# Homes of their own for the first token tiles and for prepared weight tiles in an eight-core AdaLN kernel

**Trace summary.** One profiled execution on the slowest core, in us unless ns is written; L12 is line 12 of the kernel. 1 busy time (PEld: TensorE's weight loads), 2 busy tenths in 40 slices (PEclk: granted clock), 3 DMA queues, 4 the chain that ended last, 5 costly groups with the idle time before them and its releaser, 6 DMA issues.

```text
span 2122.5 us, 27429 instructions; the slowest of 8 cores (2108.5 to 2122.5 us)
## 1 busy us (share of the span) xinstructions
PE 1977.7 (93%) x9760; PEld 912.5 (43%) x9952; DVE 1523.2 (72%) x1127; ACT 1218.2 (57%) x1468; POOL 93.4 (4%) x139
## 2 busy tenths in 40 slices
PE   4675999998999999999999999999999999959997
PEld 2332445444444444444444444444444444424443
DVE  3405781688967896689768886888588948884872
ACT  4334544554676557654865587547665776433483
POOL 0010001000000000000000000000000000000000
PEclk9787999999999999999999999999999999979999
DMA  9695886385568765876488648854885578516676
GB/s 295 232 250 176 273 296 206 140 226 210 199 170 208 229 229 164 208 240 239 159 199 238 238 150 200 249 211 179 181 233 219 205 165 233 179 60 173 205 162 155
DMA packets 64292, 434.09 MB, mean 205 GB/s; under 512 B 7680, under 2 KB 7936, under 8 KB 14624
## 3 DMA queue, kind: packets, MB, share of 16 engines
q1 hardware_dynamic: 46512, 332.57, 46.4%
q0 software_dynamic: 17648, 99.76, 20.8%
HBM read 343.04 MB, written 89.26 MB: 204 GB/s over the span
## 4 chain that ended last, share of the span: by engine, by line
PE 82%; DMA 7%; DVE 5%; issue 3%; ACT 2%; DVEq 0%; SPq 0%; ACTq 0%; POOL 0%; POOLq 0%
PE z L540 16%; PE z L543 15%; PE z L538 15%; PE w L540 12%; PE w L543 11%; PE w L538 11%; DMA XR<-wmod 2%; DMA ws_d<-SQ 1%; DMA XA<-wint 1%; DMA SQ<-mr_d 1%; DMA ws_d<-SS 1%; DVE YB L761 1%; PE w L560 1%; DVE XA L842 1%; ACT OR L1131 1%
## 5 line engine op out<-in xcount | busy, mean ns | idle before, releaser
L538 PE MATMUL z<-OR,WR 128*128 128x512 bf16 x1593 | 612.7, 385 | 64.4 <-DVE OR L705 41.5
L540 PE MATMUL z<-OR,WR 128*128 128x512 bf16 x1663 | 639.9, 385 | 5.5 <-issue 2.5
L540 PE MATMUL w<-OR,WR 128*128 128x512 bf16 x1279 | 489.1, 382 | 4.8 <-issue 2.2
L538 PE MATMUL w<-OR,WR 128*128 128x512 bf16 x1217 | 465.8, 383 | 0.1
L543 PE MATMUL z<-OR,WR 128*128 128x512 bf16 x1630 | 427.3, 382 | 1.8
L543 PE MATMUL w<-OR,WR 128*128 128x512 bf16 x1258 | 326.7, 380 | 1.2
L538 PEld LDWEIGHTS z<-OR,WR 128*128 128x128 bf16 x1664 | 164.6, 99 | 270.3 <-issue 81.9
L543 PEld LDWEIGHTS z<-OR,WR 128*128 128x128 bf16 x1664 | 164.2, 99 | 201.2 <-issue 8.5
L540 PEld LDWEIGHTS z<-OR,WR 128*128 128x128 bf16 x1664 | 164.5, 99 | 197.4 <-issue 9.1
L705 DVE TENSOR_TENSOR OR<-YB,OR 128x2048 bf16<-128x2048 f32 x48 | 110.0, 2291 | 140.0 <-ACT OR L1131 140.0
L538 PEld LDWEIGHTS w<-OR,WR 128*128 128x128 bf16 x1280 | 126.2, 99 | 156.3 <-issue 10.7
(11 more groups left out here) (156 smaller groups left out, 2030.9 us busy)
## 6 DMA issues: line engine op xcount, KB each, us to landing
WR<-ws_d SPq DMA_DIRECT2D x168, 1024.0 KB, 6.6
SQ<-xt SPq DMA_DIRECT2D x32, 1024.0 KB, 7.1
XA<-x SPq DMA_DIRECT2D x32, 1024.0 KB, 13.8
out<-XC SPq DMA_DIRECT2D x28, 1024.0 KB, 10.4
out<-XC POOLq DMA_DIRECT2D x28, 1024.0 KB, 15.9
XC<-x POOLq DMA_DIRECT2D x21, 1024.0 KB, 11.6
XR<-wmod POOLq DMA_DIRECT2D x32, 512.0 KB, 9.5
SS<-mr_d POOLq DMA_DIRECT2D x14, 1024.0 KB, 5.7
```

Source lines behind the costliest of these rows:

```text
L538: te.matmul(ps[:], WR[:, wslot, 0, kk, c], OR[:, oslot, 0, kk, :], start=(first and kk == 0), stop=False, skip_group_check=True)
L540: te.matmul(ps[:], WR[:, wslot, 0, kk, c], OR[:, oslot, 1, kk, :], start=False, stop=False, skip_group_check=True)
```

**Old kernel.**

| | before |
|---|---|
| median of 3 runs | 2119.79 us |
| profiled execution, its own time and its span | 2124.45 us, 2122.5 us |
| spans of the 8 cores | 2108.5 to 2122.5 us |
| mean granted clock by core | 0.970 to 0.976 |
| TensorE (PE) busy | 1977.7 us, 93% |
| VectorE (DVE) busy | 1523.2 us, 72% |
| ScalarE (ACT) busy | 1218.2 us, 57% |
| HBM traffic | 432.3 MB, 204 GB/s over the span |

**Reference program.**

```python
mod = (silu(c) @ wmod).reshape(16, 6, 1, 1024)       # c 16x1024, wmod 1024x6144
sa, ca, ga, sb, cb, gb = (mod[:, i] for i in range(6))
ga, gb = [(2 * (g >= 0) - 1) * maximum(abs(g), 0.25) for g in (ga, gb)]
h = layernorm(x) * (1 + ca) + sa                     # x 16x4096x1024 float32
h = einsum('btd,ed->bte', h, w_in) + b_in
state = sigmoid(a) * state + b * h_t                 # a scan over the 4096 tokens
x = x + ga * (einsum('btd,ed->bte', y, w_out) + b_out)
h = layernorm(x) * (1 + cb) + sb
x = x + gb * tanh(h @ weight @ aux_weight1 @ aux_weight2 + bias)
```

**Patch.** For the opening, the four token tiles of the first chunk each get a tile of their own (three quarters of `XC` and half of `SQ`), and are loaded ahead of the projection's weight `win`; ScalarE sums them before it prepares weight tiles. The first seven prepared tiles go through five staging homes instead of two. Two raw weight tiles that were loaded twice are kept in their slots. The first two layer norms spread their statistics through ScalarE's DMA queue instead of GpSimd's. The token tiles of the second chunk come earlier, and its layer norm moves from the second main product into the plain products before it. At the last projection-in product (`n == NG - 4`) four `apply` steps move from before the scans into the product behind, and the last eviction and its scan alternate by 512 columns (`evict_scan`).

```diff
@@ -35,7 +35,9 @@
 SW = [0, 1, 2, 3, 3, 2, 1, 4, 5, 6, 7, 8, 8, 7, 6, 9]
 SO = [0, 1, 1, 0, 2, 3, 3, 2, 4, 5, 5, 4, 6, 7, 7, 6]
-R_SLOT = [0, 1, 2, 0, 1, 2, 1, 0, 2, 1]
+R_SLOT = [0, 1, 2, 1, 0, 2, 1, 0, 1, 2]
+R_COUNT = [1, 1, 1, 2, 1, 2, 3, 2, 4, 2]
 W_SLOT = [0, 1, 2, 0, 2, 1, 2, 0, 1, 0]
 O_SLOT = [0, 1, 2, 1, 1, 2, 0, 2]
...
@@ -160,8 +162,17 @@
         Z = [stp.enter_context(nc.psum_tensor(f"z{i}", [128, 512], F32)) for i in range(4)]
         W = [stp.enter_context(nc.psum_tensor(f"w{i}", [128, 512], F32)) for i in range(4)]
-        OST = [SS[:].rearrange("p a b c -> p (a b) c").bitcast(BF16),
-               SQ[:, 0].bitcast(BF16)]
+        SSV = SS[:].rearrange("p a b c -> p (a b) c")
+        OST = [SSV.bitcast(BF16), SQ[:, 0].bitcast(BF16), YB[:, 0].bitcast(BF16),
+               YB[:, 2].bitcast(BF16), YB[:, 1].bitcast(BF16)]
+        STG = [0, 1, 2, 3, 4, 0, 1] + [0, 1] * 7
+        XT = [SQ[:, 1], XC[:, 1], XC[:, 3], XC[:, 2], SQ[:, 1], SQ[:, 0], SSV, SQ[:, 1]]
+        XT_SEM = [1, 3, 4, 5, 1, 0, 2, 1]
+        for K_ in range(2, NCH):
+            XT += [SQ[:, 0], SQ[:, 1]] * 2
+            XT_SEM += [0, 1] * 2
         WU = [XR[:, 0:2, :].rearrange("p a (b c) -> p (a b) c", c=128),
               XR[:, 2:4, :].rearrange("p a (b c) -> p (a b) c", c=128),
               TT[:].rearrange("p a (b c) -> p (a b) c", c=128)]
...
@@ -294,12 +307,12 @@
         def sync_program(sy):
             def raw_load(j):
-                if j in (3, 4):
-                    sy.wait_ge(s_wlo, j - 2)
+                if j == 3:
+                    sy.wait_ge(s_wlo, 2)
                 elif j in (5, 6, 7):
                     sy.wait_ge(s_ev, ev_cnt(0, (EV22, EV12, EV11)[j - 5], 3))
-                elif j >= 8:
-                    sy.wait_ge(s_wlo, j - 2)
+                elif j == 8:
+                    sy.wait_ge(s_wlo, 7)
                 src = (a1_h if j < 5 else wt_h)[W_QUAD[j % 5]]
                 sy.dma_start(out=SV[:, R_SLOT[j]], in_=src).then_inc(s_rw[R_SLOT[j]], 16)
...
@@ -307,8 +320,8 @@
                 z = 7 * w + e
                 sy.wait_ge(s_plo, z + 1)
                 sy.dma_start(out=ws_d[w, PREP_O[e]].rearrange("p h k c -> p (h k c)"),
-                             in_=OST[z % 2].rearrange("p a c -> p (a c)")
-                             ).then_inc(s_po[z % 2], 16)
+                             in_=OST[STG[z]].rearrange("p a c -> p (a c)")
+                             ).then_inc(s_po[STG[z]], 16)
             def weight_load(q):
                 if q >= 7 * NG:
...
@@ -346,19 +357,19 @@
             def xt_load(K, b, h):
                 L = 4 * K + 2 * b + h
-                if K < 2:
-                    if L:
-                        sy.wait_ge(s_tk, 4 * L)
-                    if L == 4:
-                        sy.wait_ge(s_ap, 4)
-                else:
+                if L == 4:
+                    sy.wait_ge(s_ap, 4)
+                elif L in (5, 6):
+                    stored(sy, 13)
+                elif L == 7:
+                    sy.wait_ge(s_tk, 20)
+                elif K >= 2:
                     sy.wait_ge(s_tk, 4 * (L - 1))
                     sy.wait_ge(s_su, 4 * (K - 1))
-                    sy.wait_ge(s_po[1], 16 * 10)
-                u = xt_buf(K, h)
-                sy.dma_start(out=SQ[:, u].rearrange("p a c -> p (a c)"),
+                    stored(sy, 20)
+                sy.dma_start(out=XT[L].rearrange("p a c -> p (a c)"),
                              in_=xt_h[K, b, :, 2 * h:2 * h + 2].rearrange("p i c -> p (i c)")
-                             ).then_inc(s_xt[u], 16)
+                             ).then_inc(s_xt[XT_SEM[L]], 16)
             def store(k, i):
...
@@ -377,24 +388,19 @@
             sy.dma_start(out=YB[:, 1], in_=a2_h[1]).then_inc(s_yq[1], 16)
             sy.dma_start(out=YB[:, 3], in_=a2_h[3]).then_inc(s_yq[3], 16)
             raw_load(3)
-            xt_load(0, 0, 0)
+            for b in range(2):
+                for h in range(2):
+                    xt_load(0, b, h)
             for q in (0, 3, 2, 1):
                 sy.dma_start(out=XA[:, q], in_=win_h[q]).then_inc(s_xq[q], 16)
-            xt_load(0, 0, 1)
-            raw_load(4)
-            prep_out(0, 0)
-            prep_out(0, 1)
-            xt_load(0, 1, 0)
-            prep_out(0, 2)
-            prep_out(0, 3)
-            prep_out(0, 4)
-            xt_load(0, 1, 1)
-            prep_out(0, 5)
+            for e in range(6):
+                prep_out(0, e)
             sy.wait_ge(s_plo, 7)
             for q in (0, 1, 3, 2):
                 sy.dma_start(out=XA[:, q], in_=x_h[0, q]).then_inc(s_xq[q], 16)
             prep_out(0, 6)
             weight_load(0)
+            sy.wait_ge(s_c4, 16)
             sy.wait_ge(s_olo, 4)
             for q in (0, 3, 1, 2):
                 sy.dma_start(out=YB[:, q], in_=wout_h[q]).then_inc(s_yq[q], 16)
...
@@ -420,6 +426,10 @@
                         store(kp, 2)
                     if n == 0 and o == 4:
                         xt_load(1, 0, 0)
+                        xt_load(1, 0, 1)
+                        xt_load(1, 1, 0)
+                    if n == 0 and o == 6:
+                        xt_load(1, 1, 1)
                     if t == 1 and k >= 1 and k + 1 < NCH:
                         if o in (3, 4):
                             xt_load(k + 1, 0, o - 3)
...
@@ -745,6 +738,24 @@
                         ve.scalar_tensor_tensor(dst[:, q, m], ps[m][:], res_scale(n, i, m)[0],
                                                 sv[:, m], ALU.mult, ALU.add).then_inc(s_ev, 1)
+            def evict_scan(n):
+                k = SEQ[n][1]
+                q = RES_Q[3]
+                ve.wait_ge(s_scan, 4 * (k - 1) + 4)
+                for m in range(4):
+                    ve.wait_ge(s_mm, mm_cnt(n, 6, m))
+                    ve.wait_ge(s_cp, ev_cnt(n, CP1, m))
+                    ve.scalar_tensor_tensor(YB[:, q, m], W[m][:], res_scale(n, 3, m)[0],
+                                            SV[:, 0, m], ALU.mult, ALU.add).then_inc(s_ev, 1)
+                    ve.wait_ge(s_ev, ev_cnt(n, EV11, m))
+                    last = ve.tensor_tensor_scan(
+                        YB[:, q, m], avs[:, m:m + 1].broadcast_to([128, 512]),
+                        YB[:, q, m], CAR[:, q, m], ALU.mult, ALU.add)
+                mark(last)
+                settle()
+                ve.tensor_copy(CAR[:, q], YB[:, q, :, 511:512]).then_inc(s_scan, 1)
             def scan(n, i):
                 k = SEQ[n][1]
                 q = RES_Q[i]
...
@@ -834,7 +845,10 @@
                 q = APPLY_Q[i]
                 b = q % 2
                 if i == 0:
-                    ve.wait_ge(s_b4, 16 * (l + 1))
+                    if l < 2:
+                        ve.wait_ge(s_c4, 16 * (l + 1))
+                    else:
+                        ve.wait_ge(s_b4, 16 * (l - 1))
                 if of_x(l):
                     ve.wait_ge(s_xq[q], 16 * (chunk_of(l) + 2))
                 if not of_x(l):
...
@@ -874,11 +888,13 @@
             ve.tensor_tensor(bb[:], vecs[:, 1], vecs[:, 2], ALU.mult)
             w_lo(3)
             o_lo(2)
+            o_lo(3)
+            variance(0)
             prep_lo(0, 0)
             prep_lo(0, 1)
+            rstd(0)
             prep_s(0, 0)
             prep_lo(0, 2)
-            o_lo(3)
             prep_lo(0, 3)
             prep_s(0, 1)
             prep_s(0, 2)
...
@@ -906,6 +920,13 @@
                 le = ln_early(n)
                 ll = LN_LAST if k == NCH - 1 else 2 * k + 2
                 lp = ln_ahead(n - 1) if n else None
+                if n == NG - 4:
+                    le_ap = None
+                else:
+                    le_ap = le
+                if n == NG - 3:
+                    lp = ln_early(n - 1)
                 la = ln_ahead(n)
                 if n and not late_in:
...
@@ -967,35 +988,25 @@
                 lo(n, 5)
                 if lp is not None:
                     apply(lp, 3)
-                if n == 1:
-                    apply(le, 0)
-                    apply(le, 1)
                 if n == 0:
                     prep_lo(1, 6)
                 evict(n, EV22)
                 lo(n, 6)
-                if n == 1:
-                    apply(le, 2)
-                elif le is not None:
-                    apply(le, 0)
-                    apply(le, 1)
+                if le_ap is not None:
+                    apply(le_ap, 0)
+                    apply(le_ap, 1)
                 evict(n, EV12)
                 if nx:
-                    if n == 1 or le is None:
+                    if le_ap is None:
                         traw(n + 1, 0)
                         lo(n + 1, 0)
                     else:
-                        apply(le, 2)
+                        apply(le_ap, 2)
                         lo(n + 1, 0)
                         traw(n + 1, 0)
-                        apply(le, 3)
-                if n == 1:
-                    apply(le, 3)
```

(163 more changed lines are left out.)

1 line of the change is left out of this document (removed).

**After the run.** The kernel now needs 3.1% less time.

The changed kernel takes 2055.85 us (median of 4 runs, 2054.77 to 2064.56) against 2119.79 us, about 64 us less; the ratio is 0.9686 with an interval of 0.9632 to 0.9741. The forecast of 2078 us had the direction right and two thirds of the size. In some runs the cores of one die show a lower granted clock (0.82 to 0.90 instead of 0.97 or more) and take longer; the ratios leave such runs out, and where two of an experiment's four were of this kind, the two others are given instead of a median.

What follows compares the result with a forecast made beforehand. TensorE was taken to bound the kernel, busy 93% of the span. About 33 us from the opening and about 9 us near the end, together 42 us, gave 2119.8 - 42 = 2078 us, with a range of 2055 to 2101.

Steps and rivals of the forecast that it cites:

- The opening is where TensorE idles, and the rest is bound by it: TensorE is busy 93% of the span; from 50 to 200 us, where the change acts, it idles 57.8 us.
- Two waits for staging homes, 15.5 and 13.4 us on the chain: Opening: ScalarE and the modulation evictions queued behind stand before prepared tiles; five homes take most of this away.
- The broadcast of 22.8 us leaves the path: Opening: with all four token tiles summed early, the first statistics' broadcast can land while plain products still run.
- the 51.7 us of these three waits: Opening: chain time of the staging-home waits and the first statistics' broadcast together; about 33 us was expected back.
- the later weight: Opening: three more 1 MB tiles ahead of the projection's weight make its last quarter land about 10 us later.
- the tighter transfers: Opening: already busy transfers are packed tighter, so the wait for modulation weights grows; 8 us taken off.
- Two norm tiles leave the queue near the end, 9 us: Near the end, TensorE waits 22.3 us; four VectorE passes of 2.3 us leave ahead of the last scans, about 9 us.

**Why the prediction was right in direction and too small.**

The change makes the kernel 64 us faster (2119.8 to 2055.9 us); 2078 us had been forecast, with a range down to 2055. The measured time lies 0.9 us inside the range's lower end. That the range holds it is luck: of the sum's terms one had the wrong cause, one was taken off in vain, one was too small and one was missing.

**The main cause** is the order in which ScalarE and GpSimd serve the opening, not the buffers that the change is named for. TensorE's early products and modulation steps wait for evictions on ScalarE, and the first main product waits for a broadcast of statistics. The change puts the eviction of the second pair of plain products (`g_evict(0, 1)`) ahead of the last three prepared tiles (108.3 to 74.8 us), and sends the statistics through ScalarE's queue instead of behind GpSimd's modulation loads, each of which waits for a step of TensorE. The first main product starts 46.8 us earlier. With the evictions alone put back the changed kernel took 2072.8 us, with the statistics alone put back 2072.5, with both 2082.3: 26 us of the 64, the largest part, and 30.8 of the 46.8. With the staging homes, the token tiles' homes and their early loads all undone, and these two orders kept but for one more prepared tile ahead of the eviction, it took 2063.8 us: 8 us.

Point by point:

- *The opening is where TensorE idles, and the rest is bound by it.* Right. It idled 57.8 us between 50 and 200 us and now 28.9, and over 1300 us in the middle the lead stays at 52 to 54 us.
- *Two waits for staging homes, 15.5 and 13.4 us on the chain, go with five homes.* Wrong in cause. With two homes put back ScalarE stood 22.0 us before them and the kernel took 2057.1 us, no longer than with five (2055.9 us, its runs from 2054.8 to 2064.6). The chain named the store because ScalarE's order had put TensorE's evictions behind it; what helps is to take the evictions out from behind. In the changed kernel ScalarE stands 18.1 us for the statistics' store in the same place, and with two homes that wait shrank as the other came back. Such a wait costs at most some 6 us there (without that store on ScalarE the step behind plain product 5 came at 115.8 instead of 121.4 us); what two homes would cost without it was not tried.
- *The broadcast of 22.8 us leaves the path.* Right in mechanism, wrong in what was priced. Its length was counted; what held it was its place behind modulation load 19 (issued at 151.35 us, with the square root taken at 127.8). Put back there in the changed kernel, the norm begins 20.3 us later and the kernel is 17 us slower.
- *18 us are taken off the 51.7 us of these three waits for the later weight and the tighter transfers.* Wrong: the opening gave 46.8 us, not 33. That 51.7 comes close is chance, since 28.9 us of it, the staging homes, were not what gave the gain. The 250 to 290 GB/s behind the later weight are not in the rows that the forecast cites, which show 214 to 257. With the weight ahead of three of the token tiles again the time did not improve, 2058.5 us, so its place costs nothing. TensorE's waits for modulation weights did grow, from 13.6 to 25.5 us in sum over the first 420 us, but inside the lead that is counted above.
- *Two norm tiles leave the queue near the end, 9 us.* Too small by 5. All four tiles leave VectorE's queue, 18.4 us at 4.6 each, where I counted the two behind the last but one eviction and not the two ahead of it. The wait went from 22.3 to 9.1 us, and the end alone in the kernel before gave a ratio of 0.9933, 14 us. Of the 18.4 us, 13.2 show: VectorE now comes early to the last but one eviction and waits 3.9 us for TensorE there.
- *Missing from the sum: the second chunk's norm.* It left the second main product, where VectorE carried four tiles of 4.6 us between operands that TensorE needs, for the plain products, where VectorE stands 19 and 22 us at a stretch with the norm put back. Put back, it gave the changed kernel a ratio of 0.9762 to the kernel before instead of 0.9686, from two runs and with intervals that overlap; its records from the fourth to the eighth main product lie 13 to 15 us behind. In the changed kernel the lead grows by 15 us (37.5 to 52.4) across the second main product and the one behind it.

Undone one group at a time these are 26 + 8 + about 15 + 14 = 63 us against 64 measured; that they add up so well is partly chance, since the delays act on one another (the evictions and the statistics cost 17 us each when put back alone, 26 together) and 8 us of lead were lost in between.

Open: in plain products 8 to 15 the lead shrinks from 45.5 to 37.5 us. It is not the norm that moved there: with it put back TensorE's last modulation step came at 334.4 us, without at 335.1. TensorE waits there 6.0 us for modulation weights in place of 1.9, and from the first copy for these products to the first operand of the second main product it takes 87.2 us at a granted clock of 0.94, where it took 80.6 at 0.98; what makes these loads late was not tried. Nor were the two raw weight tiles that are no longer loaded twice, the place of the second chunk's token tiles and statistics, or `evict_scan` apart from the norm tiles. Of the opening's 46.8 us, 16 stay with both orders put back; the named parts and the orders were not all undone at once.

Beside these numbers stands the Trainium skill, "PSUM — Partial Sum Buffer", section "Engine vs sequencer instructions": the queues of ScalarE, VectorE and GpSimd are strictly first in, first out. This case's traces agree: the eviction moved with its place in ScalarE's program, 74.8 us ahead of three prepared tiles, 104.2 us behind them. The Trainium skill, "DMA: Bandwidth & Descriptors", section "Issuing engines are not separate DMA queues", says that transfers started by different engines share the same 16 DMA engines, and that only issuing time is saved. On the first, neither queue was the faster one here: the 8 KB store of the statistics landed after 7.1 to 23.7 us through ScalarE's and after 7.3 to 18.2 us through GpSimd's. On the second, more was gained here than issuing time (0.78 us for the store on GpSimd, 0.40 us on ScalarE): the waits that stood ahead of the transfer on GpSimd went, and with them 17 us.

**What to carry to other kernels.**

A wait on the chain names what ended last, not what to remove: ask which instructions stand behind the waiting one in its engine's order, and whether they could go ahead; moving four evictions was worth 17 us here, 10 of them without the statistics' store on ScalarE, and three more staging homes nothing. A transfer that the next stage needs should not stand in a queue behind transfers that wait for the stage before it. Count all the work that a change takes out of an engine's queue ahead of the waiting operand, also the part ahead of the last eviction, and look for moves far from the stretch that the change is named for.

**What the runs showed of the hardware.**

The first store of statistics, 8 KB from 128 partitions into DRAM, landed after 7.1 to 23.7 us in the ten profiles. With the DMA engines 27% busy it took 7.1 us. With them busy throughout it took 7.3 us in the kernel before, 10.8 with two staging homes, 15.8 and 18.2 us with the statistics on GpSimd's queue, and 23.2 us in the changed kernel, where the three 0.5 MB weight loads of one buffer that were issued meanwhile took 16.3 us in the median. So it can take longer than a transfer of 64 times its size, and a busy share does not tell how long; what does was not tried. The forecast had no term for it.
